# ScalarE takes a group's normalization and row scaling from GpSimd, and an f32 product becomes three f16 matmuls

## Chip, cores and metric

The kernel runs on one core of one Trainium2 chip. The metric is the device time of one execution in microseconds (us). Engine names are those of the profile: PE (TensorE), PEld (its weight loads), ACT (ScalarE), DVE (VectorE), POOL (GpSimd), SP (SyncE, which issues all transfers).

## What is computed

One graph attention layer with a residual and a layer norm. x and the second input are 6144x128 f32, the weight is 128x128 f32, adj is 6144x6144 int32.

```python
anchor = einsum('md,de,ne->mn', x, weight, inp)
scores = where(adj > 0, anchor, -2**32 + 1)
atten  = softmax(scores / 0.07, axis=1)
y      = x + atten @ inp
out    = (y - mean(y)) / sqrt(var(y) + 1e-5)      # over the last axis
```

## The kernel before

The 6144 rows are cut into 12 groups of 512 rows (4 tiles of 128), and the 6144 columns into 3 thirds of 2048. A group with a third is a unit: 36 units of 16 steps, so 48 steps a group. One loop variable t counts steps, and every engine runs its own loop over the same t with its share of the work; what each does at which t is written out by hand in small functions (x_at, q_at, rows_at, o_at). "Step n" below means t modulo 48, counted so that a new group's third unit ends at step 0.

To keep f32 accuracy, an operand of a large product is split into a high and a low f16 half, and the product is three f16 matmuls (high by high, high by low, low by high).

- PE at each step: three score matmuls (L411 to L413) for a 128x512 piece, 20 steps ahead, into one of two double banks S, and three matmuls of the probabilities with the second input (L429 to L431) into O, which are written for an earlier step; at steps 1 and 2 of a unit there are none of the latter, and at steps 15 and 0 twice as many. Every second step it transposes four blocks of probabilities (L388) into one of three banks T, which are taken in turn. A T bank also serves the transposes of x (turn_x, L361, step 17), the product of x with the weight (L369, step 25) and the transposes of the finished O (L395). take_bank waits until the bank's user of three turns ago was read.
- DVE: every second step it adds the mask to two score pieces and keeps the maximum (add_mask, L621), which frees the S bank: a score matmul at step t needs the sum of step t-2. It writes the low half of the transposed probabilities (split_low, L646), the low half of the rows that the DMA transposes (L656, every fourth step: 1, 5, 9, ...), the low half of q (L605, step 25). In steps 5 to 15 behind a group's third unit come row sums (L683 to L691), the merge (L671), the residual (L699) and the statistics (L704, L705); at step 45 the power of two of the next rows of x (L580 to L590).
- ACT: exponentials (L489), high halves (L502, L512), the copies out of O (L519) and of x transposed (copy_xT, L474, both at step 17), the high half of q (L480).
- POOL: two instructions for each half mask (L287, L289); before an odd half it waits for a row_low_ready of DVE's L656. Once a group it scales four tiles of x by a power of two (even_rows, L297) ahead of mask pair 8, and normalizes the group before last (normalize, L304 to L307) ahead of mask pair 2.
- SP, in this order for each mask pair: loads of adj, the transposing DMA of rows; once a group the load of x, which waits for the normalization of three groups back, and the store.

At the start DVE finds the largest magnitudes (L561), from which come the powers of two that scale everything (q_scale, k_scale); between its pieces it writes the low half of q for group 0. At the end POOL takes the root of the last group's variance (root_variance) and DVE normalizes its four tiles (L711), which two stores take out.

Of the kernel before, what the change touches and what calls it, by code (L numbers as in the profile page):

```python
# [9 lines left out]
TINY = 2.0**-40  # L10
PROB_SHIFT = 2.0**14
EXP_BITS = 0x7F800000

# [24 lines left out]
def build(nc, x, adj, inp, weight, out):  # L38
# [41 lines left out]
    with ctx:  # L80
# [25 lines left out]
        x_even = sb("x_even", [P, TILES, D], f32)  # L106
        xT = sb("xT", [P, TILES * P], f32)
        x_mag = sb("x_mag", [P, TILES], f32)
# [9 lines left out]
        ident16 = sb("ident16", [P, P], f16)  # L118
        w_sb = sb("w_sb", [P, D], f32)
        part_mags = sb("part_mags", [P, K_PIECES], f32)  # L120
        mags = sb("mags", [P, P], f32)
# [3 lines left out]
        k_scale = sb("k_scale", [P, 1], f32)  # L125
        q_scale = sb("q_scale", [P, 1], f32)
        e_scale = sb("e_scale", [P, 1], f32)
        o_scale = sb("o_scale", [P, 1], f32)
        half = sb("half", [P, TILES], f32)

        S = [ctx.enter_context(nc.psum_tensor(f"S{b}", [P, 2 * CH], f32)) for b in range(2)]
# [60 lines left out]
        k_by_dve, k_by_act = sem("k_by_dve"), sem("k_by_act")  # L192
        turned, xT_ready, qhigh_set, qlow_set = sem("turned"), sem("xT_ready"), sem("qhigh_set"), sem("qlow_set")
        clamped, mask_ready = sem("clamped"), sem("mask_ready")
# [6 lines left out]
        y_ready, stats_ready, out_ready, stored = sem("y_ready"), sem("stats_ready"), sem("out_ready"), sem("stored")  # L201
        e_ready, rstd_ready, last_ready = sem("e_ready"), sem("rstd_ready"), sem("last_ready")
        dve_step, pool_step = sem("dve_step"), sem("pool_step")
# [15 lines left out]
        def _(sp):  # L219
# [47 lines left out]
            store(GROUPS - 2)  # L267
            for i in range(0, TILES, 2):
                sp.wait_ge(last_ready, i + 2)
                to = out[((GROUPS - 1) * TILES + i) * P:((GROUPS - 1) * TILES + i + 2) * P, :]  # L270
                sp.dma_start(to.rearrange("(t p) d -> p t d", p=P), o_sb[:, i:i + 2]).then_inc(stored, 16)
            sp.wait_ge(stored, 16 * (GROUPS + 1))

        @block.gpsimd
        def _(pool):
            steps = Steps(pool, pool_step)
            nc.gpsimd.memset(ident[:], 0.0).then_inc(zeroed, 1)
            pool.wait_ge(zeroed, 1)
            nc.gpsimd.affine_select(out=ident[:], in_=ident[:], compare_op=ALU.not_equal, fill=1.0, base=0,
                                    pattern=[[-1, P]], channel_multiplier=1).then_inc(ident_ready, 1)  # L280
            steps.done(nc.gpsimd.memset(half[:], -0.5))

            def make_mask(m):
# [7 lines left out]
            def even_rows(g):  # L291
                pool.wait_ge(xres_in[g % X_RING], 16 * (g // X_RING + 1))
                pool.wait_ge(x_rec_ready, g + 1)
                if g:
                    pool.wait_ge(turned, turn_of["x", g - 1] + 1)
                for i in range(TILES):
                    last = nc.gpsimd.tensor_scalar(x_even[:, i], x_res[:, g % X_RING, i], x_rec[:, i:i + 1], 1.0,  # L297
                                                   ALU.mult, ALU.mult)
                last.then_inc(x_even_ready, 1)

            def normalize(g):
                pool.wait_ge(stats_ready, TILES * (g + 1))
                wait(pool, stored, 16 * g)
                steps.done(nc.gpsimd.tensor_scalar(rstd[:], meanvar[:, :, 1], 1.0, EPS, ALU.mult, ALU.add))  # L304
                steps.done(nc.gpsimd.tensor_tensor(rstd[:], rstd[:], half[:], ALU.pow))
                for i in range(TILES):
                    nc.gpsimd.tensor_scalar(o_sb[:, i], x_res[:, g % X_RING, i], meanvar[:, i, 0:1], rstd[:, i:i + 1],  # L307
                                            ALU.subtract, ALU.mult).then_inc(out_ready, 1)
# [18 lines left out]
            normalize(GROUPS - 2)  # L327
            root_variance(GROUPS - 1)

        @block.tensor  # L330
        def _(pe):
# [8 lines left out]
            def take_bank(kind, index):  # L340
# [8 lines left out]
                elif was == "x":  # L349
                    pe.wait_ge(xT_ready, at + 1)  # L350
                elif was == "q":
# [12 lines left out]
            def product_of_x(g):  # L364
                b = take_bank("q", g)
                pe.wait_ge(xT_ready, g + 1)
                if g == 0:
                    pe.wait_ge(w_in, 16)
                nc.tensor.matmul(b[:], w_sb[:], xT[:], start=True, stop=True).then_inc(turned, 1)  # L369

# [89 lines left out]
        def _(act):  # L460
# [8 lines left out]

            def copy_xT(g):  # L470
                act.wait_ge(turned, turn_of["x", g] + 1)
                if g:
                    act.wait_ge(turned, turn_of["q", g - 1] + 1)
                nc.scalar.copy(xT[:], bank("x", g)[:]).then_inc(xT_ready, 1)  # L474

            def q_high(g):
                act.wait_ge(turned, turn_of["q", g] + 1)
                if g >= 2:
                    act.wait_ge(s_ready, THIRDS * STEPS // 2 * (g - 1))
                nc.scalar.activation(qT[0][:, g % 2], bank("q", g)[:], ACT.Copy, scale=q_scale[:]).then_inc(qhigh_set, 1)  # L480

# [38 lines left out]

            copy_xT(0)
            act.wait_ge(scales_ready, 1)
            q_high(0)
            act.wait_ge(scales_ready, 2)
# [5 lines left out]
            for t in range(FIRST, LAST):  # L530
# [4 lines left out]
                if x_at(t) is not None:  # L535
                    copy_xT(x_at(t))
                if q_at(t) is not None:
# [11 lines left out]
                if late == 0 and 0 <= C < N_TILES:  # L549
                    split_rows_high(C)  # L550

        @block.vector
        def _(dve):
# [44 lines left out]
            def copy_k(j):  # L598
                dve.wait_ge(turned, turn_of["k", j] + 1)
                nc.vector.tensor_copy(kT[:, :, j * CH:(j + 1) * CH],  # L600
                                      bank("k", j)[:].bitcast(f16).rearrange("p (h c) -> p h c", h=2)).then_inc(k_by_dve, 1)

            def q_low(g):
                dve.wait_ge(qhigh_set, g + 1)
                nc.vector.scalar_tensor_tensor(out=qT[1][:, g % 2], in0=bank("q", g)[:], scalar=q_scale[:], in1=qT[0][:, g % 2],  # L605
                                               op0=ALU.mult, op1=ALU.subtract).then_inc(qlow_set, 1)
# [99 lines left out]

            def normalize_last():
                dve.wait_ge(rstd_ready, 1)
                dve.wait_ge(stored, 16 * (GROUPS - 1))
                for i in range(TILES):  # L710
                    nc.vector.tensor_scalar(o_sb[:, i], x_res[:, (GROUPS - 1) % X_RING, i], meanvar[:, i, 0:1], rstd[:, i:i + 1],  # L711
# [7 lines left out]
            power_of_two(1)  # L719
            nc.vector.tensor_scalar(q_scale[:], rec[:, 0:1], 2.0**6, None, ALU.mult).then_inc(scales_ready, 1)  # L720
            magnitude(0)
            magnitude(1)
            dve.wait_ge(scales_ready, 1)
            q_low(0)
# [18 lines left out]
            for t in range(FIRST, LAST + STEPS):  # L743
# [64 lines left out]
```

## Time and profile before

| | us |
|---|---|
| median of 3 runs | 966.86 (966.46 to 967.79) |
| profiled execution, its own time | 966.53 |
| its span | 964.7 |
| PE busy | 924.5 (96%) |
| DVE busy | 875.0 (91%) |
| ACT busy | 650.5 (67%) |
| POOL busy | 709.8 (74%) |

The profiled execution's time is 1.8 us longer than its span, which starts with the first and ends with the last instruction or transfer. Shares are of the span. The chain that ended last is 77% PE, 13% DVE and 7% issue. The mean granted TensorE clock is 0.994 of full speed.

### The profile page before, as it was taken

What the parts mean: (1) busy time and instruction counts of PE and PEld (TensorE: products, weight loads), DVE (VectorE), ACT (ScalarE), POOL (GpSimd) and SP (SyncE); (2) the same over time, 40 slices, a digit from 0 to 9 for tenths busy, and PEclk for the clock granted to TensorE, in tenths of its full rate; (3) what the DMA queues carried; (4) which work ended last, traced back from release to release, by engine and by line L of the source; (5) the groups of instructions that cost most, each with busy time, mean ns of one, the idle gap of its engine ahead of it and who ended that gap; (6) DMA issues with size and microseconds to landing.
All of it is one profiled execution on the core that took longest, in us unless ns stands there. A gap on an engine that the chain in (4) does not pass through costs nothing.

```text
span 964.7 us, 15722 instructions
## 1 busy us (share of the span) xinstructions
PE 924.5 (96%) x4926; PEld 508.1 (53%) x4926; DVE 875.0 (91%) x1641; ACT 650.5 (67%) x827; POOL 709.8 (74%) x699
## 2 busy tenths in 40 slices
PE   2789999999999999999999999999999999999995
PEld 1345555555555555555555555555555555555553
DVE  6898899899899899999999999989989989989985
ACT  2676766667666776766776766777666766667772
POOL 2998676976877877877787787687697687787620
PEclk9989999999999999999999999999999999999998
DMA  9699999999999999999999999999999999999953
GB/s 296 195 231 252 264 264 265 237 251 260 237 257 269 242 272 251 253 260 269 258 257 258 259 271 247 253 258 271 268 238 252 268 246 273 264 239 260 201 95 66
DMA packets 360131, 237.03 MB, mean 246 GB/s; under 512 B 304624, under 2 KB 323184, under 8 KB 360048
## 3 DMA queue, kind: packets, MB, share of 16 engines
q1 hardware_dynamic: 360048, 236.03, 101.3%
q8 instruction: 39, 0.64, 0.3%
q14 instruction: 44, 0.36, 0.1%
HBM read 157.35 MB, written 3.15 MB: 166 GB/s over the span
## 4 chain that ended last, share of the span: by engine, by line
PE 77%; DVE 13%; issue 7%; ACT 2%; DMA 0%; DVEq 0%; POOL 0%; POOLq 0%; ACTq 0%; SPq 0%
PE O L429 11%; PE O L431 11%; PE O L430 11%; PE S L411 10%; PE S L413 10%; PE S L412 10%; PE T L388 10%; DVE scores L621 5%; DVE rows L656 3%; DVE acc L671 1%; PE T L395 1%; PE T L369 1%; ACT scores L489 1%; DVE v_low L595 1%; DVE x_res L699 1%
## 5 line engine op out<-in xcount | busy, mean ns | idle before, releaser
L287 POOL TENSOR_SCALAR mask<-adj_sb 128x1024 bf16<-128x1024 int32 x288 | 327.9, 1139 | 179.5 <-DVE rows L656 152.5
L489 ACT ACTIVATE scores<-scores,nbias,e_row 128x2048 f32<-128x2048 f32 x144 | 301.6, 2094 | 149.9 <-DVE nbias L631 149.9
L289 POOL TENSOR_SCALAR mask<-mask 128x1024 bf16<-128x1024 bf16 x288 | 314.5, 1092 | 23.9
L646 DVE SCALAR_TENSOR_TENSOR pT<-T,pT 128x512 f16<-128x512 f32 x288 | 197.6, 686 | 52.5 <-ACT pT L502 47.1
L411 PE MATMUL S<-kT,qT_high 128*128 128x512 f16 x576 | 220.4, 383 | 1.9 <-DVE half_peak L621 1.8
L412 PE MATMUL S<-kT,qT_high 128*128 128x512 f16 x576 | 220.1, 382 | 0.0
L413 PE MATMUL S<-kT,qT_low 128*128 128x512 f16 x576 | 219.8, 382 | 0.0
L429 PE MATMUL O<-pT,v_high 128*128 128x512 f16 x576 | 218.3, 379 | 0.9 <-DVE pT L646 0.6
L431 PE MATMUL O<-pT,v_low 128*128 128x512 f16 x576 | 218.3, 379 | 0.0
L430 PE MATMUL O<-pT,v_high 128*128 128x512 f16 x576 | 218.3, 379 | 0.0
L502 ACT ACTIVATE pT<-T 128x512 f16<-128x512 f32 x288 | 168.3, 584 | 58.9 <-PE T L388 58.9
L656 DVE SCALAR_TENSOR_TENSOR rows<-scores,rows 128x1024 f16<-128x1024 f32 x144 | 186.0, 1292 | 0.0
L621 DVE CUSTOM_DVE_ANT_0 scores<-S,mask,half_peak 128x1024 f32<-128x1024 f32 x144 | 183.7, 1275 | 0.6 <-PE S L413 0.6
L388 PEld LDWEIGHTS T<-ident,scores 128*128 128x128 f32 x1152 | 144.1, 141 | 56.6 <-issue 1.3
L388 PE MATMUL T<-ident,scores 128*128 128x128 f32 x1152 | 173.3, 273 | 0.2 <-ACT scores L489 0.2
L512 ACT ACTIVATE rows<-scores 128x1024 f16<-128x1024 f32 x144 | 150.6, 1046 | 0.0
L621 DVE CUSTOM_DVE_ANT_0 scores<-S,mask,peak 128x1024 f32<-128x1024 f32 x96 | 122.4, 1275 | 0.4 <-PE S L413 0.4
L413 PEld LDWEIGHTS S<-kT,qT_low 128*128 128x128 f16 x576 | 56.7, 99 | 69.1 <-issue 2.0
L429 PEld LDWEIGHTS O<-pT,v_high 128*128 128x128 f16 x576 | 56.4, 98 | 68.1 <-DVE pT L646 0.8
L431 PEld LDWEIGHTS O<-pT,v_low 128*128 128x128 f16 x576 | 56.4, 98 | 68.0
L430 PEld LDWEIGHTS O<-pT,v_high 128*128 128x128 f16 x576 | 56.4, 98 | 66.9
L411 PEld LDWEIGHTS S<-kT,qT_high 128*128 128x128 f16 x576 | 56.7, 99 | 41.7 <-DVE half_peak L621 6.1
(77 smaller groups left out, 587.9 us busy)
## 6 DMA issues: line engine op xcount, KB each, us to landing
adj_sb<-in_adj_dram SPq DMA_DIRECT2D x288, 512.0 KB, 5.0
x_res<-in_x_dram SPq DMA_DIRECT2D x12, 256.0 KB, 3.4
out_dram<-o_sb SPq DMA_DIRECT2D x11, 256.0 KB, 3.3
scores<-in_L_gnn_input_dram SPq DMA_DIRECT2D x3, 768.0 KB, 7.6
pT<-rows SPq DMA_TRANSPOSE x144, 6.9
scores<-in_L_gnn_input_dram SPq DMA_DIRECT2D x1, 512.0 KB, 8.2
scores<-in_L_gnn_input_dram SPq DMA_DIRECT2D x1, 256.0 KB, 6.5
out_dram<-o_sb SPq DMA_DIRECT2D x2, 128.0 KB, 1.8
```

The source lines that it names most:

```text
L287: nc.gpsimd.tensor_scalar(half_mask, adj_sb[:, m % ADJ_RING], 1.0, 0.0, ALU.min, ALU.max).then_inc(clamped, 1)
L289: nc.gpsimd.tensor_scalar(half_mask, half_mask, BIG, -BIG, ALU.mult, ALU.add).then_inc(mask_ready, 1)
L388: last = nc.tensor.transpose(b[:, at:at + P], scores[:, U % 2, D + i, of:of + P], ident[:])
L411: nc.tensor.matmul(b, qT[0][:, g % 2, rows], kT[:, 0, cols], start=True, stop=False)
L412: nc.tensor.matmul(b, qT[0][:, g % 2, rows], kT[:, 1, cols], start=False, stop=False)
L413: last = nc.tensor.matmul(b, qT[1][:, g % 2, rows], kT[:, 0, cols], start=False, stop=True)
L429: nc.tensor.matmul(O[:], v[0][:, n], high, start=(j == 0), stop=False)
L430: nc.tensor.matmul(O[:], v[0][:, n], low, start=False, stop=False)
L431: nc.tensor.matmul(O[:], v[1][:, n], high, start=False, stop=(j == STEPS - 1)).then_inc(pv_done, 1)
L489: nc.scalar.activation(p, p, ACT.Exp, bias=nbias[:, U % 2, i:i + 1], scale=e_row[:, U // THIRDS % 2, i:i + 1], accum_out=sums[:, U % 3, i: ...
L621: nc.vector.tensor_tensor_reduce(out=scores[:, U % 2, i, cols], in0=S[pair % 2][:], in1=mask[:, pair % (2 * TILES)], scale=1.0, scalar=bef ...
L656: nc.vector.scalar_tensor_tensor(out=rows[:, C % ROW_RING, 0:D, 1], in0=scores[:, U % 2, 0:D, j * CH:(j + 1) * CH], scalar=PROB_SHIFT, in1 ...
```

## The change

- even_rows and normalize move from POOL to ACT. The scaling of a group's x stands at ACT's step 6, the four tiles of a normalization one by one at steps 26, 28, 30 and 32. ACT computes out = rstd * y + shift, and POOL, in root_variance ahead of mask pair 0, now gives rstd and shift = -mean * rstd (two more 128x4 instructions).
- In the last group DVE normalizes two tiles and ACT the other two.
- x transposed is scaled by 2^10 and split into f16 halves: the high one by ACT (x_high, in place of copy_xT), the low one by DVE (x_low, new, step 17, ahead of that step's L656). The weight is split once at the start. The product is three f16 matmuls in place of one f32 matmul (which the profile shows as two).
- q's scale becomes a constant in place of a tensor.

```diff
+X_SHIFT, W_SHIFT = 2.0**10, 2.0**10
+Q_SHIFT = 2.0**6 / (X_SHIFT * W_SHIFT)
...
+        def even_at(t):
+            g = (t + 42) // 48
+            return g if (t + 42) % 48 == 0 and 1 <= g < GROUPS else None
+
+        def norm_at(t):
+            g, k = divmod(t - 74, 48)
+            return (g, k // 2) if 0 <= g < GROUPS - 1 and k in (0, 2, 4, 6) else None
...
             def root_variance(g):
                 pool.wait_ge(stats_ready, TILES * (g + 1))
                 steps.done(nc.gpsimd.tensor_scalar(rstd[:], meanvar[:, :, 1], 1.0, EPS, ALU.mult, ALU.add))
-                nc.gpsimd.tensor_tensor(rstd[:], rstd[:], half[:], ALU.pow).then_inc(rstd_ready, 1)
-
-            even_rows(0)
+                steps.done(nc.gpsimd.tensor_tensor(rstd[:], rstd[:], half[:], ALU.pow))
+                steps.done(nc.gpsimd.tensor_tensor(shift[:], meanvar[:, :, 0], rstd[:], ALU.mult))
+                nc.gpsimd.tensor_scalar(shift[:], shift[:], -1.0, 0.0, ALU.mult, ALU.add).then_inc(norm_ready, 1)
+
             for n in range(N_TILES):
-                g, r = divmod(n, THIRDS * TILES)
-                if r == 8 and g + 1 < GROUPS:
-                    even_rows(g + 1)
-                if r == 2 and g >= 2:
-                    normalize(g - 2)
+                if n % (THIRDS * TILES) == 0 and n >= 2 * THIRDS * TILES:
+                    root_variance(n // (THIRDS * TILES) - 2)
...
-                nc.tensor.matmul(b[:], w_sb[:], xT[:], start=True, stop=True).then_inc(turned, 1)
+                nc.tensor.matmul(b[:], w_half[0][:], xT[0][:], start=True, stop=False)
+                nc.tensor.matmul(b[:], w_half[0][:], xT[1][:], start=False, stop=False)
+                nc.tensor.matmul(b[:], w_half[1][:], xT[0][:], start=False, stop=True).then_inc(turned, 1)
...
+            def even_rows(g):
+                act.wait_ge(xres_in[g % X_RING], 16 * (g // X_RING + 1))
+                act.wait_ge(x_rec_ready, g + 1)
...
+                for i in range(TILES):
+                    last = nc.scalar.activation(x_even[:, i], x_res[:, g % X_RING, i], ACT.Copy, scale=x_rec[:, i:i + 1])
+                last.then_inc(x_even_ready, 1)
+
+            def normalize(g, i):
+                act.wait_ge(norm_ready, g + 1)
+                wait(act, stored, 16 * g)
+                nc.scalar.activation(o_sb[:, i], x_res[:, g % X_RING, i], ACT.Identity, bias=shift[:, i:i + 1],
+                                     scale=rstd[:, i:i + 1]).then_inc(out_ready, 1)
...
-                nc.scalar.copy(xT[:], bank("x", g)[:]).then_inc(xT_ready, 1)
+                nc.scalar.activation(xT[0][:], bank("x", g)[:], ACT.Copy, scale=X_SHIFT).then_inc(xhigh_set, 1)
...
+                if even_at(t) is not None:
+                    even_rows(even_at(t))
+                if norm_at(t) is not None:
+                    normalize(*norm_at(t))
...
+            def x_low(g):
+                dve.wait_ge(xhigh_set, g + 1)
...
+                nc.vector.scalar_tensor_tensor(out=xT[1][:], in0=bank("x", g)[:], scalar=X_SHIFT, in1=xT[0][:],
+                                               op0=ALU.mult, op1=ALU.subtract).then_inc(xlow_set, 1)
...
             magnitude(0)
+            x_low(0)
+            dve.wait_ge(whigh_set, 1)
+            nc.vector.scalar_tensor_tensor(out=w_half[1][:], in0=w_sb[:], scalar=w_scale[:], in1=w_half[0][:],
+                                           op0=ALU.mult, op1=ALU.subtract).then_inc(wlow_set, 1)
             magnitude(1)
...
+                if x_at(t) is not None:
+                    x_low(x_at(t))
                 if q_at(t) is not None:
                     q_low(q_at(t))
...
-            normalize_last()
+            normalize_last((0, 1))
```

## Rows read from the trace of the kernel before

**Rows 1.** busy time by engine in one group's stretch: us, then PE, PEld, DVE, ACT, POOL

```profile
323.77:399.53 75.76, 75.56 (x403) 41.46 (x403) 70.63 (x134) 52.59 (x67) 59.11 (x59) 1.00 1.10 252
```

**Rows 2.** chain that ended last, same stretch: start us, us, what

```profile
379.42 0.22 PE S L412
...
399.53 0.86 PE T L369 x2
```

**Rows 3.** timeline of PE, steps 8, 12, 17 and 20

```profile
372.03 0.60 PE L388 MATMUL T<-ident,scores 128*128 128x128 f32 x4
...
372.60 0.39 PE L411 MATMUL S<-kT,qT_high 128*128 128x512 f16 x1
...
378.23 0.60 PE L388 MATMUL T<-ident,scores 128*128 128x128 f32 x4
...
379.03 0.39 PE L411 MATMUL S<-kT,qT_high 128*128 128x512 f16 x1 [0.20 <-DVE half_peak L621]
...
387.68 0.60 PE L361 MATMUL T<-ident,x_even 128*128 128x128 f32 x4
...
391.14 0.60 PE L388 MATMUL T<-ident,scores 128*128 128x128 f32 x4
...
391.58 0.38 PE L411 MATMUL S<-kT,qT_high 128*128 128x512 f16 x1
```

**Rows 4.** timeline of DVE, steps 5 to 18, and step 33

```profile
369.53 0.69 DVE L691 TENSOR_SCALAR rtotal<-rtotal,o_scale 128x4 f32<-128x4 f32 x1
...
377.69 1.27 DVE L621 CUSTOM_DVE_ANT_0 scores<-S,mask,peak 128x1024 f32<-128x1024 f32 x1
...
386.66 0.18 DVE L705 BATCH_NORM_AGGREGATE meanvar<-bn 128x2 f32<-128x6 f32 x1
...
388.74 1.21 DVE L656 SCALAR_TENSOR_TENSOR rows<-scores,rows 128x1024 f16<-128x1024 f32 x1
...
389.87 1.28 DVE L621 CUSTOM_DVE_ANT_0 scores<-S,mask,peak 128x1024 f32<-128x1024 f32 x1
...
413.24 1.85 DVE L656 SCALAR_TENSOR_TENSOR rows<-scores,rows 128x1024 f16<-128x1024 f32 x1
```

**Rows 5.** timeline of POOL in and after that stretch

```profile
361.16 1.41 POOL L297 TENSOR_SCALAR x_even<-x_res,x_rec 128x128 f32<-128x128 f32 x4
...
369.16 1.04 POOL L289 TENSOR_SCALAR mask<-mask 128x1024 bf16<-128x1024 bf16 x1
...
386.55 1.04 POOL L287 TENSOR_SCALAR mask<-adj_sb 128x1024 bf16<-128x1024 int32 x1
...
397.92 0.20 POOL L304 TENSOR_SCALAR rstd<-meanvar 128x4 f32<-128x4 f32 x1
...
399.36 3.13 POOL L307 TENSOR_SCALAR o_sb<-x_res,meanvar,rstd 128x128 f32<-128x128 f32 x4
...
412.98 1.04 POOL L287 TENSOR_SCALAR mask<-adj_sb 128x1024 bf16<-128x1024 int32 x1
```

**Rows 6.** timeline of ACT, steps 9 and 17

```profile
376.14 2.10 ACT L489 ACTIVATE scores<-scores,nbias,e_row 128x2048 f32<-128x2048 f32 x1 [2.88 <-DVE nbias L631]
...
388.36 0.59 ACT L474 COPY xT<-T 128x512 f32<-128x512 f32 x1
```

**Rows 7.** groups by line: busy us, mean ns, idle before

```profile
L646 DVE SCALAR_TENSOR_TENSOR pT<-T,pT 128x512 f16<-128x512 f32 x288 | 197.6, 686 | 52.5 <-ACT pT L502 47.1 <-PE O L431 4.0
...
L496 ACT ACTIVATE shrink<-fall 128x4 f32<-128x4 f32 x24 | 4.5, 189 | 0.0
```

**Rows 8.** timeline of the lead-in

```profile
9.00 2.08 PE L369 MATMUL T<-xT,w_sb 128*128 128x512 f32 x2 [0.68 <-ACT xT L474]
...
9.78 1.75 DVE L561 TENSOR_REDUCE part_mags<-scores 128x1 f32<-128x1536 f32 x1 [0.53 <-DMA scores<-in_L_gnn_input_dram]
...
11.98 0.75 DVE L605 SCALAR_TENSOR_TENSOR qT_low<-T,q_scale,qT_high 128x512 f16<-128x512 f32 x1 [0.45 <-ACT qT_high L480]
```

**Rows 9.** timeline of the end

```profile
961.38 1.11 DVE L711 TENSOR_SCALAR o_sb<-x_res,meanvar,rstd 128x128 f32<-128x128 f32 x4 [1.44 <-POOL rstd L313]
```

More of the change, by code:

```diff
@@ L106, in build @@
         x_even = sb("x_even", [P, TILES, D], f32)
-        xT = sb("xT", [P, TILES * P], f32)
+        xT = [sb(f"xT_{h}", [P, TILES * P], f16) for h in ("high", "low")]
         x_mag = sb("x_mag", [P, TILES], f32)
@@ L119, in build @@
         w_sb = sb("w_sb", [P, D], f32)
+        w_half = [sb(f"w_{h}", [P, D], f16) for h in ("high", "low")]
         part_mags = sb("part_mags", [P, K_PIECES], f32)
@@ L125, in build @@
         k_scale = sb("k_scale", [P, 1], f32)
-        q_scale = sb("q_scale", [P, 1], f32)
+        w_scale = sb("w_scale", [P, 1], f32)
         e_scale = sb("e_scale", [P, 1], f32)
@@ L129, in build @@
         half = sb("half", [P, TILES], f32)
+        shift = sb("shift", [P, TILES], f32)
         S = [ctx.enter_context(nc.psum_tensor(f"S{b}", [P, 2 * CH], f32)) for b in range(2)]
@@ L267, in _ @@
             store(GROUPS - 2)
[L268 to L271, printed above, removed]
+            last = out[(GROUPS - 1) * TILES * P:, :].rearrange("(t p) d -> p t d", p=P)
+            sp.wait_ge(last_ready, 2)
+            sp.dma_start(last[:, 0:2], o_sb[:, 0:2]).then_inc(stored, 16)
+            sp.wait_ge(out_ready, TILES * (GROUPS - 1) + 2)
+            sp.dma_start(last[:, 2:4], o_sb[:, 2:4]).then_inc(stored, 16)
             sp.wait_ge(stored, 16 * (GROUPS + 1))
@@ L289, in make_mask @@
                 nc.gpsimd.tensor_scalar(half_mask, half_mask, BIG, -BIG, ALU.mult, ALU.add).then_inc(mask_ready, 1)
[L291 to L308, printed above, removed]
             def root_variance(g):
@@ L326, in _ @@
                 make_mask(2 * n + 1)
-            normalize(GROUPS - 2)
+            root_variance(GROUPS - 2)
             root_variance(GROUPS - 1)
@@ L349, in take_bank @@
                 elif was == "x":
-                    pe.wait_ge(xT_ready, at + 1)
+                    pe.wait_ge(xlow_set, at + 1)
                 elif was == "q":
@@ L468, in copy_k, with x_high @@
                                bank("k", j)[:].bitcast(f16).rearrange("p (h c) -> p h c", h=2)).then_inc(k_by_act, 1)
-            def copy_xT(g):
+            def even_rows(g):
+                act.wait_ge(xres_in[g % X_RING], 16 * (g // X_RING + 1))
+                act.wait_ge(x_rec_ready, g + 1)
+                if g:
+                    act.wait_ge(turned, turn_of["x", g - 1] + 1)
+                for i in range(TILES):
[6 more added lines that the diff above has]
+                                     scale=rstd[:, i:i + 1]).then_inc(out_ready, 1)
+            def x_high(g):
                 act.wait_ge(turned, turn_of["x", g] + 1)
@@ L479, in q_high @@
                     act.wait_ge(s_ready, THIRDS * STEPS // 2 * (g - 1))
-                nc.scalar.activation(qT[0][:, g % 2], bank("q", g)[:], ACT.Copy, scale=q_scale[:]).then_inc(qhigh_set, 1)
+                nc.scalar.activation(qT[0][:, g % 2], bank("q", g)[:], ACT.Copy, scale=Q_SHIFT).then_inc(qhigh_set, 1)
             def exponentials(n):
@@ L519, in copy_o @@
                 nc.scalar.copy(oT[:], O[:]).then_inc(oT_ready, 1)
-            copy_xT(0)
+            even_rows(0)
+            x_high(0)
             act.wait_ge(scales_ready, 1)
+            nc.scalar.activation(w_half[0][:], w_sb[:], ACT.Copy, scale=w_scale[:]).then_inc(whigh_set, 1)
             q_high(0)
@@ L535, in _ @@
                 if x_at(t) is not None:
-                    copy_xT(x_at(t))
+                    x_high(x_at(t))
                 if q_at(t) is not None:
@@ L601, in copy_k @@
                                       bank("k", j)[:].bitcast(f16).rearrange("p (h c) -> p h c", h=2)).then_inc(k_by_dve, 1)
+            def x_low(g):
+                dve.wait_ge(xhigh_set, g + 1)
+                if g:
+                    dve.wait_ge(turned, turn_of["q", g - 1] + 1)
+                nc.vector.scalar_tensor_tensor(out=xT[1][:], in0=bank("x", g)[:], scalar=X_SHIFT, in1=xT[0][:],
+                                               op0=ALU.mult, op1=ALU.subtract).then_inc(xlow_set, 1)
             def q_low(g):
                 dve.wait_ge(qhigh_set, g + 1)
-                nc.vector.scalar_tensor_tensor(out=qT[1][:, g % 2], in0=bank("q", g)[:], scalar=q_scale[:], in1=qT[0][:, g % 2],
+                nc.vector.scalar_tensor_tensor(out=qT[1][:, g % 2], in0=bank("q", g)[:], scalar=Q_SHIFT, in1=qT[0][:, g % 2],
                                                op0=ALU.mult, op1=ALU.subtract).then_inc(qlow_set, 1)
@@ L705, in statistics, with normalize_last @@
                 nc.vector.bn_aggr(meanvar[:, i], bn[:, i]).then_inc(stats_ready, 1)
-            def normalize_last():
-                dve.wait_ge(rstd_ready, 1)
+            def normalize_last(tiles):
+                dve.wait_ge(norm_ready, GROUPS)
                 dve.wait_ge(stored, 16 * (GROUPS - 1))
-                for i in range(TILES):
+                for i in tiles:
                     nc.vector.tensor_scalar(o_sb[:, i], x_res[:, (GROUPS - 1) % X_RING, i], meanvar[:, i, 0:1], rstd[:, i:i + 1],
```

14 lines of the change are left out of this document (8 added, 6 removed).

## The prediction

> **What bounds the kernel now.** I read the busy time by stretch first, then the chain that ended last, then the timelines of the engines one by one. In a group's stretch of 75.76 us TensorE (PE) is busy 75.56, VectorE (DVE) 70.63, GpSimd (POOL) 59.11 and ScalarE (ACT) 52.59 [rows 1]; nine groups in the middle look alike. So PE is nearly full, DVE has 5 us left, ACT 23. The reader should take two things from the chain: a 128x512 f16 matmul costs PE 0.22 us, the f32 product of x 0.86 [rows 2].
>
> The busy figure hides PE's waits, since the ends of matmuls are modelled. I took them from starts. Four transposes take 0.44 us before the next score matmul may start (391.14 to 391.58). At step 8 they begin at 372.03, and the score matmul at 372.60, 0.13 late; at step 12 378.23 and 379.03, 0.37 late [rows 3]. (Steps are the loop's t modulo 48.) Both times it is the score bank that DVE must free: the score matmul of step t needs the masked sum of step t-2, and starts 1.34 us after it starts (377.69 to 379.03) [rows 3, 4]. So 0.50 us of each group is a PE wait on DVE. From step 2 to 17 DVE has no gap: the third unit's sums, merge, residual and statistics are there.
>
> Part of this queue is not DVE's work. L691, on 128x4, takes 0.69 us and ends at 370.22, just when POOL's mask instruction ends (369.16 + 1.04 = 370.20) [rows 4, 5]. L656, normally 1.21 us, takes 1.85 where it started at 413.24 and POOL was in an instruction until 414.02 [rows 4, 5]: it waited for that end, and needed 1.07 more. L646, of 128x512 from PSUM, has a mean of 686 ns [rows 7], with nothing of this kind. The Trainium skill, GPSIMD Engine Reference, "Key points", says that GpSimd shares its SBUF interfaces with VectorE and contends with two-port modes and with instructions of two SBUF inputs. The trace agrees for L656 and L691; by the page the new x_low, with one input in PSUM, is free of it and the sum stays; were it held as L656 is, up to 1.0 us a group would come on top.
>
> **The change part by part, for one group.**
>
> Product: 0.86 us becomes three f16 passes, 3 x 0.22 = 0.65 [rows 2]: -0.21 us on a full PE. The wait for x_low is eight steps old by then, so it costs nothing there. Eleven groups: -2.3.
>
> x_low: in step 17 DVE gets a 128x512 instruction ahead of L656. No trace row has it; bounds are 0.6 us (L646's form, 686 ns less the 0.08 by which neighbours overlap) and 0.75 (q_low) [rows 7, 8]. I take 0.61, the nearest form. It cannot start before ACT has written the high half: 388.36 + 0.59 = 388.95 [rows 6]. Before, L656 started at 388.74, the masked sum 1.13 later, at 389.87 [rows 4]. Now: 388.98 + 0.61 = 389.59 for L656, 390.72 for the masked sum, 392.06 for PE's score matmul of step 20, which started at 391.58 [rows 3]. That is a new PE wait of 0.48. It is anchored to PE itself (from the transposes of x at 387.68 through ACT's two copies to DVE and back), so that an earlier DVE doesn't remove it. After it split_low and the next sum are late by 0.4, with slack enough, and the wait for q_high at step 25 takes the rest. The x bank is needed at step 22, five steps later.
>
> POOL: it loses 1.41 us for the even rows, just ahead of steps 4 to 12, and 3.13 us for the four tiles at 399.36 [rows 5]. What that gives: after the even rows no wait stands before POOL's next four mask instructions. They then end near 368.9 instead of 370.20, and L691 at 369.53 finds the port free (-0.46); the small sum before it waits some 0.2 less. A DVE that is 0.67 us earlier makes the 0.50 of PE waits vanish. -0.50 in nine groups and 0.3 to 0.5 in the others: -5.0. Bounds: 0 (POOL's phase stays, or L656 of step 1 is held by it for longer than DVE's gap behind it) and 0.50, since no more wait is there to win. I take 0.50.
>
> POOL's new root_variance now sits ahead of the mask at 386.55. It must wait for the last statistics, 386.84 [rows 4], and takes 1.44 us for the sum and the power (397.92 to 399.36) [rows 5], and 0.28 each for the two new 128x4 instructions. For these the bounds are 0.20 (L304) and 1.0, the power's share of those 1.44; the plain multiply is nearest to L304. So the mask starts 2.0 us after the statistics, at 388.9, or in the new frame (DVE 0.67, PE 0.50 earlier) near 388.3, and runs to 389.3. L656 comes at 389.1 and waits 0.2 for that end, which costs 0.07 over a free start. New PE wait then: 0.55 in place of 0.48. x 11 = +6.1. Bounds 0.48 and, if the next POOL instruction gets in ahead of L656, about 1.5.
>
> ACT: even rows, four of 128x128 at step 6; the tiles one by one at steps 26 to 32. Between 189 ns for 128x4 [rows 7] and 0.59 for 128x512 [rows 6] I take 0.3 us each, so 2.4 us a group on an engine with 23 idle. The even rows stand behind split_high and ahead of the rows for the transposing DMA and the exponential of step 9, which waited 2.88 us for its bias [rows 6]. They are hidden; without that cover they would cost 1.2 us a group. x_high takes the place of a copy of the same size. The transpose queue of SP waits mostly for PE, and the x load that waits for the tiles comes some 3 us after step 32; nothing.
>
> Lead-in: DVE is the chain there. Before, magnitude 1 waited 0.53 us for data until 9.78 and q_low started at 11.98 [rows 8]. Now x_low (0.61) and w_low (128x128, about 0.3; 0.2 to 0.6) fill that wait and 0.35 more; PE starts at 10.2. At the low clock level, at which the f32 product took 2.08 [rows 8], where it costs 0.86 in a group, a pass takes twice its 0.22, so three take 1.3, and 1.5 with the fill. With q_high q_low starts near 12.5: +0.5 (0.1 to 1.2).
>
> End: DVE waited 1.44 us for POOL until 961.38 [rows 9]. Two more POOL instructions: +0.56 (0.4 to 2.1). ACT does two of the tiles meanwhile, but the two stores leave 0.5 apart as before: +0.55.
>
> **Sum.** -2.3 - 5.0 + 6.1 + 0.5 + 0.55 = -0.15 us. Against the profiled execution's own 966.53 (span 964.7) this gives 966.4; the median of the runs, 966.86, lies 0.3 above, so I say 966.7. Within 0.2%, 1.9 us, is about what a measurement of this kernel can't tell from no change.
>
> **Rivals.**
> 1. *Slower: POOL gets in ahead of L656 at step 17.* The margin is only 0.3 us. For it: POOL arrives there 2 us later than before and no longer idles. Against: the sum above. It decides when root_variance takes under 1.7 us or over 2.7. Then L656 waits up to a whole mask instruction, about +0.9 in eleven groups: 976.
> 2. *Slower: DVE's port waits stay.* Then the 0.50 isn't won back and the new wait comes on top: 966.7 + 5.0 = 971.7. For it: phases between two engines shift easily. Against: POOL has 1.4 us less to do before a fixed meeting point.
> 3. *Faster: the new wait of step 20 doesn't come*, because DVE absorbs x_low. Then only the gains are left: 966.7 - 6.1 = 960.6. Against: the chain in step 17 is counted from PE's own start.
> 4. *The move to ACT brings table loads or delays exponentials.* Priced from the rows: more than the 23 us that ACT idles in a group [rows 1] would have to go first, then all of the rest counts. The Trainium skill, ScalarE: Activation LUTs, "Table sets: the hidden batching unit", says that identity and copy are in every table set; by it no load comes and this rival falls. No row of before shows the identity function, so a small chance stays.
>
> **Chances.** Forecast case 0.42 (its own range 964.0 to 969.5: within 0.2% 0.30, slower 0.07, faster 0.05). Rival 1 0.14, rival 2 0.19, rival 3 0.14, rival 4 and waits that I don't see 0.11 (faster 0.05, same 0.03, slower 0.03). Faster 0.24, same 0.33, slower 0.43. The range takes in rivals 2 and 3 and leaves out rival 1: 960.3 to 973.5, about 0.82.
>
> **What the profile of the changed kernel would show.** Right: L691's successor at 0.2 us instead of 0.69; score matmuls of steps 8 and 12 that follow the transposes by 0.44; one of step 20 about 0.55 late; the product at 0.65; a group's period near 75.6. Wrong: a mean of the DVE row instruction L656 well over 1.3 us (rival 1), small DVE instructions still at 0.6 (rival 2), no wait at step 20 (rival 3), or ACT waited for by PE.

## The result, and the profile after

The change made the kernel slower. Median of four runs 973.32 us (972.31 to 973.47) against 966.96 (966.46 to 967.79) for the kernel before: a ratio of 1.0062, 95% interval 1.0047 to 1.0077. The profiled execution of the changed kernel took 972.31 us with a span of 970.4, against 966.53 and 964.7 before. The forecast was 966.7, within 0.2%. The time went clearly up where no change was forecast, and what happened is the mechanism that stood there as rival 1, with a chance of 0.14. The range, 960.3 to 973.5, was meant to leave rival 1 out. That 973.32 still lies in it, by 0.2 us, is luck: rival 1 came at a smaller price than given there.

In the changed kernel the score matmuls are L406 to L408, the transposes into T L383, the transposes of x L354, the product L362 to L364; DVE's masked sum is L646, split_low L671, the row instruction (before: L656) L681, the small sums of step 5 L708 to L716, the statistics L729 and L730, x_low L625, w_low L749; POOL's masks are L301 and L303, root_variance L307 to L310.

Busy time of the same group's stretch as in [rows 1], from product to product (columns as there):

```profile
325.35:401.63 76.28, 75.22 (x405) 41.47 (x404) 70.63 (x135) 55.36 (x75) 51.71 (x52) 1.00 1.05 256
```

The group takes 0.52 us more, although PE has 0.34 us less to do, DVE's busy sum is the same, POOL's 7.4 us less. No engine got more work on the path: a wait did this. The view of PE's waits (engine, line, what it waited for: us in all, times, longest) names it:

```profile
PE S L406 <- DVE half_peak L646: 11.0, 11, 1.1
```

PE's timeline shows where. In a row: start, us, engine, line, instruction, idle time before it.

```profile
373.56 0.60 PE L383 MATMUL T<-ident,scores 128*128 128x128 f32 x4
374.00 0.38 PE L406 MATMUL S<-kT,qT_high 128*128 128x512 f16 x1
...
379.61 0.60 PE L383 MATMUL T<-ident,scores 128*128 128x128 f32 x4
...
380.05 0.38 PE L406 MATMUL S<-kT,qT_high 128*128 128x512 f16 x1
...
388.69 0.60 PE L354 MATMUL T<-ident,x_even 128*128 128x128 f32 x4
...
392.16 0.60 PE L383 MATMUL T<-ident,scores 128*128 128x128 f32 x4
...
393.82 0.39 PE L406 MATMUL S<-kT,qT_high 128*128 128x512 f16 x1 [1.06 <-DVE half_peak L646]
```

These answer to [rows 3]. At steps 8 and 12 the score matmul now follows its transposes by 0.44, the undisturbed distance: both waits are gone. At step 20 it follows by 1.66, so it is 1.22 late, where 0.55 was forecast.

DVE's timeline, against [rows 4]:

```profile
369.96 0.15 DVE L708 SCALAR_TENSOR_TENSOR total<-total,shrink 128x4 f32<-128x4 f32 x1
...
370.56 0.23 DVE L716 TENSOR_SCALAR rtotal<-rtotal,o_scale 128x4 f32<-128x4 f32 x1
...
387.22 0.18 DVE L730 BATCH_NORM_AGGREGATE meanvar<-bn 128x2 f32<-128x6 f32 x1
...
390.01 0.69 DVE L625 SCALAR_TENSOR_TENSOR xT_low<-T,xT_high 128x512 f16<-128x512 f32 x1 [0.62 <-ACT xT_high L484]
390.62 1.94 DVE L681 SCALAR_TENSOR_TENSOR rows<-scores,rows 128x1024 f16<-128x1024 f32 x1
392.49 1.27 DVE L646 CUSTOM_DVE_ANT_0 scores<-S,mask,peak 128x1024 f32<-128x1024 f32 x1
```

And POOL's:

```profile
387.49 0.20 POOL L307 TENSOR_SCALAR rstd<-meanvar 128x4 f32<-128x4 f32 x1 [0.44 <-DVE meanvar L730]
387.77 1.02 POOL L308 TENSOR_TENSOR rstd<-rstd,half 128x4 f32<-128x4 f32 x1
388.87 0.20 POOL L309 TENSOR_TENSOR shift<-meanvar,rstd 128x4 f32<-128x4 f32 x1
389.16 0.20 POOL L310 TENSOR_SCALAR shift<-shift 128x4 f32<-128x4 f32 x1
389.32 1.04 POOL L301 TENSOR_SCALAR mask<-adj_sb 128x1024 bf16<-128x1024 int32 x1
390.44 1.05 POOL L303 TENSOR_SCALAR mask<-mask 128x1024 bf16<-128x1024 bf16 x1
```

Read the two together. The row instruction L681 comes up at 390.62. The second mask instruction began 0.18 us earlier, at 390.44, and ends at 391.49. L681 ends at 392.56 = 391.49 + 1.07: it waited for POOL's end, just as in the case at 413.24 of [rows 4]. PE gets the masked sum behind it 0.72 us later than it would have.

Where the time went, from the starts of x's copy on ACT (the row of step 17, once a group):

| us | before | after |
|---|---|---|
| lead-in and group 0: first such copy (group 1) at | 85.55 | 84.98 |
| first period, group 1 to 2 | 75.56 | 75.54 |
| each of the next nine, mean | 75.75 | 76.28 |
| last copy to the end of the span | 121.8 | 123.4 |

Nine times 0.52 is +4.7, the last stretch +1.6, the lead-in -0.6, together +5.7: the difference of the spans. The last stretch holds one more wait of step 20 (+1.22), one more product (-0.21) and the later end (+0.53, below). The +0.52 is -0.21 for the product, -0.50 for the waits of steps 8 and 12, and +1.22 for the wait of step 20.

### The profile page after: what moved, and what is told of

It reads as the page before. It is cut to its first block, busy times and chain, and to the rows that moved or that the text cites. A ratio compares the mean times of both kernels' runs of the same rounds, so it can differ in the third digit from the quotient of the medians.

```text
span 970.4 us, 15826 instructions
## 1 busy us (share of the span) xinstructions
PE 917.2 (95%) x4938; PEld 506.3 (52%) x4938; DVE 875.7 (90%) x1652; ACT 683.0 (70%) x922; POOL 629.3 (65%) x631
## 4 chain that ended last, share of the span: by engine, by line
PE 88%; DVE 7%; issue 2%; ACT 1%; DMA 0%; POOL 0%; ACTq 0%; DVEq 0%; SPq 0%; POOLq 0%
PE O L424 12%; PE O L426 12%; PE O L425 12%; PE S L406 12%; PE S L407 12%; PE T L383 12%; PE S L408 12%; DVE rows L681 3%; DVE scores L646 2%; PE T L390 2%; ACT xT_high L484 1%; PE T L371 1%; DVE v_low L613 1%; DVE part_mags L579 0%; DMA x_res<-in_x_dram 0%
## 5 line engine op out<-in xcount | busy, mean ns | idle before, releaser
L301 POOL TENSOR_SCALAR mask<-adj_sb 128x1024 bf16<-128x1024 int32 x288 | 304.1, 1056 | 263.4 <-DVE rows L681 232.5
L303 POOL TENSOR_SCALAR mask<-mask 128x1024 bf16<-128x1024 bf16 x288 | 305.5, 1061 | 23.7
L671 DVE SCALAR_TENSOR_TENSOR pT<-T,pT 128x512 f16<-128x512 f32 x288 | 197.6, 686 | 54.6 <-ACT pT L512 50.4
L406 PE MATMUL S<-kT,qT_high 128*128 128x512 f16 x576 | 219.2, 381 | 11.0 <-DVE half_peak L646 11.0
L408 PE MATMUL S<-kT,qT_low 128*128 128x512 f16 x576 | 218.6, 380 | 0.0
L681 DVE SCALAR_TENSOR_TENSOR rows<-scores,rows 128x1024 f16<-128x1024 f32 x144 | 190.4, 1322 | 0.0
L646 DVE CUSTOM_DVE_ANT_0 scores<-S,mask,half_peak 128x1024 f32<-128x1024 f32 x144 | 183.6, 1275 | 0.0
L383 PE MATMUL T<-ident,scores 128*128 128x128 f32 x1152 | 172.9, 273 | 1.5 <-ACT scores L499 1.5
L383 PEld LDWEIGHTS T<-ident,scores 128*128 128x128 f32 x1152 | 143.8, 141 | 57.8 <-issue 2.7
L646 DVE CUSTOM_DVE_ANT_0 scores<-S,mask,peak 128x1024 f32<-128x1024 f32 x96 | 122.4, 1275 | 0.5 <-PE S L408 0.4
L408 PEld LDWEIGHTS S<-kT,qT_low 128*128 128x128 f16 x576 | 56.5, 98 | 68.4 <-issue 0.8
L406 PEld LDWEIGHTS S<-kT,qT_high 128*128 128x128 f16 x576 | 56.5, 98 | 47.1 <-DVE half_peak L646 13.6
```

The lines of the kernel that those rows point to most:

```text
L383: last = nc.tensor.transpose(b[:, at:at + P], scores[:, U % 2, D + i, of:of + P], ident[:])
L406: nc.tensor.matmul(b, qT[0][:, g % 2, rows], kT[:, 0, cols], start=True, stop=False)
L408: last = nc.tensor.matmul(b, qT[1][:, g % 2, rows], kT[:, 0, cols], start=False, stop=True)
L646: nc.vector.tensor_tensor_reduce(out=scores[:, U % 2, i, cols], in0=S[pair % 2][:], in1=mask[:, pair % (2 * TILES)], scale=1.0, scalar=bef ...
L681: nc.vector.scalar_tensor_tensor(out=rows[:, C % ROW_RING, 0:D, 1], in0=scores[:, U % 2, 0:D, j * CH:(j + 1) * CH], scalar=PROB_SHIFT, in1 ...
```

## The experiments

All times are medians; intervals are those of the ratio to the kernel before, run on the same chip. That kernel's median there lay between 966.70 and 966.96, so differences between experiments are good to some 0.3 us. "Period" is the mean of the nine inner groups as in the table above. Unless it says otherwise, an edit is one of the changed kernel; the diffs are cut to the lines that matter. Two theories stood for the loss: the clash of L681 with POOL's second mask instruction at step 17 is most of it, or it lies with the new instruction x_low as such or with the moves to ACT, wherever POOL's instructions fall.

**e_late_root: root_variance one mask pair later.** From the changed kernel:

```diff
-                if n % (THIRDS * TILES) == 0 and n >= 2 * THIRDS * TILES:
+                if n % (THIRDS * TILES) == 1 and n >= 2 * THIRDS * TILES:
                     root_variance(n // (THIRDS * TILES) - 2)
```

> The changed kernel with POOL's root_variance one mask pair later (pair 1 instead of pair 0), so that POOL is idle when DVE's row instruction L681 of step 17 starts. Theory A (of the 1.22 us that PE waits at step 20, 0.48 come from x_low's place behind ScalarE and 0.74 from a POOL mask instruction that starts 0.2 us ahead of L681): the wait falls to about 0.5, L681 of step 17 to 1.21 us, the time by 0.74 in ten groups, to about 966 us. Rival B (POOL is a bystander, the whole 1.2 comes from x_low and ScalarE): no change, 973 us.

966.06 us, ratio 0.999 (0.9981 to 1.0), period 75.55. DVE and PE at steps 17 and 20:

```profile
387.77 0.69 DVE L625 SCALAR_TENSOR_TENSOR xT_low<-T,xT_high 128x512 f16<-128x512 f32 x1 [0.61 <-ACT xT_high L484]
388.37 1.22 DVE L681 SCALAR_TENSOR_TENSOR rows<-scores,rows 128x1024 f16<-128x1024 f32 x1
...
389.91 0.60 PE L383 MATMUL T<-ident,scores 128*128 128x128 f32 x4
...
390.85 0.39 PE L406 MATMUL S<-kT,qT_high 128*128 128x512 f16 x1 [0.34 <-DVE half_peak L646]
```

L681 is back at 1.22 us and the matmul of step 20 is 0.94 - 0.44 = 0.50 late. So 0.72 of the 1.22 was the clash, and 0.50 is x_low in the queue, which was the forecast's 0.48.

**e_pad1 and e_pad3: one, and three, idle 128x4 instructions more in root_variance.** POOL gets more to do in the changed kernel, and nothing else differs. The diff is e_pad1's; e_pad3 has range(3):

```diff
                 nc.gpsimd.tensor_scalar(shift[:], shift[:], -1.0, 0.0, ALU.mult, ALU.add).then_inc(norm_ready, 1)
+                for _ in range(1):
+                    steps.done(nc.gpsimd.tensor_scalar(pad[:], half[:], 1.0, 0.0, ALU.mult, ALU.add))
```

> The changed kernel with one more 128x4 instruction on POOL at the end of root_variance (0.28 us of additional work a group). Theory A: POOL's first mask instruction now starts at 0.28 later and is the one that L681 meets at its end, instead of the second at its start: L681 waits about nothing, PE's wait falls from 1.2 to about 0.5, the time falls by 7 us to about 966 although POOL works more. Rival D (more POOL work ahead of the masks costs time, or is hidden): 973 to 976.

965.63 us, ratio 0.9994 (0.9984 to 1.0003), period 75.55. One more instruction of 0.28 us on POOL makes the kernel 7.7 us faster than the changed one (0.73 in a period). POOL and DVE at step 17:

```profile
387.57 0.20 POOL L313 TENSOR_SCALAR pad<-half 128x4 f32<-128x4 f32 x1
387.85 1.04 POOL L302 TENSOR_SCALAR mask<-adj_sb 128x1024 bf16<-128x1024 int32 x1
388.97 2.01 POOL L304 TENSOR_SCALAR mask<-mask 128x1024 bf16<-128x1024 bf16 x1
...
388.86 1.22 DVE L684 SCALAR_TENSOR_TENSOR rows<-scores,rows 128x1024 f16<-128x1024 f32 x1
```

Now DVE's row instruction (here L684) starts 0.11 us before POOL's second mask instruction, takes its usual 1.22, and it is POOL that is held: 2.01 in place of 1.05. POOL has time to spare there, DVE has none.

> As with one additional POOL instruction, but three (0.84 us a group). Theory A: the first mask instruction runs from 0.46 us before L681 to 0.58 after its start, L681 takes about 1.65 us, PE waits 0.95: some 3 us less than the changed kernel, about 970. Rival D: 973 to 982.

969.63 us, ratio 1.004 (1.0026 to 1.0054), period 75.97:

```profile
389.53 1.64 DVE L684 SCALAR_TENSOR_TENSOR rows<-scores,rows 128x1024 f16<-128x1024 f32 x1
...
391.07 0.60 PE L386 MATMUL T<-ident,scores 128*128 128x128 f32 x4
...
392.43 0.39 PE L409 MATMUL S<-kT,qT_high 128*128 128x512 f16 x1 [0.76 <-DVE half_peak L649]
```

Here the first mask instruction runs until 390.09 and L684 ends 1.08 after that. The hold is 0.42 (1.64 - 1.22), the matmul 0.92 late: 0.50 + 0.42. The three kernels that differ only in POOL's 0, 0.28 or 0.84 us thus take 973.3, 965.6 and 969.6: the time doesn't follow POOL's work but where its instructions' edges lie against one instruction of DVE.

**e_late_low: x_low two steps later, behind the instruction that PE needs.**

```diff
-                if x_at(t) is not None:
-                    x_low(x_at(t))
...
                     split_rows_low(C)
+                if x_at(t - 2) is not None:
+                    x_low(x_at(t - 2))
```

> The changed kernel with x_low at DVE's step 19 instead of 17. DVE has the same work. Theory A: the wait for x_high and x_low go behind the masked sum of step 18, L681 starts at once after the bias, and PE's wait at step 20 falls from 1.2 us to 0.1 or less: 11 x 1.1 to 1.2 = 12 to 13 us less, about 960.5. Rival C (DVE has simply more to do in a group, 0.6 us, and passes it on wherever it stands): no change, 973.

959.75 us, ratio 0.9931 (0.9916 to 0.9946), period 75.04.

```profile
386.45 1.21 DVE L681 SCALAR_TENSOR_TENSOR rows<-scores,rows 128x1024 f16<-128x1024 f32 x1
387.58 1.28 DVE L646 CUSTOM_DVE_ANT_0 scores<-S,mask,peak 128x1024 f32<-128x1024 f32 x1
...
386.46 2.10 POOL L301 TENSOR_SCALAR mask<-adj_sb 128x1024 bf16<-128x1024 int32 x1
...
389.70 0.69 DVE L671 SCALAR_TENSOR_TENSOR pT<-T,pT 128x512 f16<-128x512 f32 x1 [0.83 <-ACT pT L512]
390.31 0.68 DVE L625 SCALAR_TENSOR_TENSOR xT_low<-T,xT_high 128x512 f16<-128x512 f32 x1
...
389.29 0.60 PE L383 MATMUL T<-ident,scores 128*128 128x128 f32 x4
389.73 0.38 PE L406 MATMUL S<-kT,qT_high 128*128 128x512 f16 x1
```

The row instruction no longer waits for ACT's high half, and x_low stands in a stretch where DVE waits for ACT anyway. The matmul of step 20 follows by 0.44; all of the 1.22 is gone, and the period is 75.75 - 0.21 - 0.50 = 75.04, as the terms say. This is the lowest median, 0.7% below the kernel before with the same instructions as the slower one.

The edit took away both parts, and the second by a hair: POOL's mask instruction starts 0.01 us behind L681 (0.01 to 0.03 in ten groups), and it is POOL that is held, 2.10 in place of 1.04. Had POOL been first, L681 would have waited for its end; by the rows that is some 0.9 us, and the matmul of step 20 has some 0.8 to spare. So this place of x_low makes the clash cheap besides (an estimate; no run shows it).

**e_both: both edits together,** e_late_root's and e_late_low's.

```diff
+                if n % (THIRDS * TILES) == 1 and n >= 2 * THIRDS * TILES:
...
+                if x_at(t - 2) is not None:
+                    x_low(x_at(t - 2))
```

> The changed kernel with x_low at step 19 and root_variance one mask pair later. Theory A: -0.21 and -0.50 a group and nothing in their place: about 0.1 us a group better at most than x_low at step 19 alone (959.75), 958.5 to 959.8. A period of 75.05 us.

959.86 us, ratio 0.9931 (0.9916 to 0.9946), period 75.03, no different from e_late_low. With x_low out of the way nothing is left at step 17 for the later root_variance to win. But POOL's mask instruction here ends 0.01 to 0.03 us before L681 starts, where in e_late_low one begins 0.01 us behind it. Were it a little late, L681 would wait for that little and not for most of an instruction (an estimate; no run shows it).

**e_both_warm: e_both with an early one-column copy on ACT besides,** which loads the function table in idle time.

```diff
+            act.wait_ge(ident_ready, 1)
+            nc.scalar.copy(warm[:], ident[:, 0:1])
             even_rows(0)
```

> As the one before it, with a copy of one column on ScalarE ahead of even_rows(0), so that the table load of 1.28 us is done before the powers of two are there. If the lead-in's chain passes it on, 1.2 us less (957.5); if PE's clock, which rises at a time of its own in the lead-in, or DVE's wait for data takes it up, no change.

960.18 us, ratio 0.993 (0.9913 to 0.9946): no difference from e_both. ACT's high half of x starts 1.12 us earlier and DVE's q_low 0.65 (12.60 for 13.25). Then a small DVE copy falls into a mask instruction of POOL and takes 1.02, where it took 0.23 in e_both:

```profile
18.02 1.05 POOL L304 TENSOR_SCALAR mask<-mask 128x1024 bf16<-128x1024 bf16 x1
18.13 1.02 DVE L591 COPY pow<-pow 128x126 f32<-128x126 f32 x1
```

The first score matmul starts at 28.07, in e_both at 27.95: the gain is gone, and the last 0.8 of it went to the same kind of clash.

**e_moves: only the moves from POOL to ACT,** with the f32 product kept (the diff is against the kernel before).

```diff
+            def even_rows(g):
+                act.wait_ge(xres_in[g % X_RING], 16 * (g // X_RING + 1))
...
+                if n % (THIRDS * TILES) == 0 and n >= 2 * THIRDS * TILES:
+                    root_variance(n // (THIRDS * TILES) - 2)
```

> Only the moves from POOL to ScalarE, with the f32 product of before (no x_low, no weight halves). Theory A: the 0.5 us a group that PE waited for DVE at steps 8 and 12 is gone (DVE's small sums find POOL idle), PE's product stays at 0.86, no wait above 0.1 us at step 20, the end is 0.56 later: 966.7 - 5.0 + 0.6, with 1 us more or less in the lead-in, 962 to 963.5. Rival (the moves help nothing or ScalarE's new work costs): 967 or more.

962.0 us, ratio 0.995 (0.9936 to 0.9965), period 75.24, no wait of PE on a masked sum in the inner groups. The moves by themselves give the forecast 0.50 a group and cost only some 0.6 us at the end. Alone they bring no loss; but the mask instruction that L681 meets in the changed kernel stands where it does because of them.

**e_product: only the f16 product,** on the kernel before.

```diff
-                nc.tensor.matmul(b[:], w_sb[:], xT[:], start=True, stop=True).then_inc(turned, 1)
+                nc.tensor.matmul(b[:], w_half[0][:], xT[0][:], start=True, stop=False)
...
+                if x_at(t) is not None:
+                    x_low(x_at(t))
```

> Only the product as three f16 matmuls, on the kernel before (POOL keeps even_rows and normalize). Theory A: -0.21 us a group from the product, the waits of steps 8 and 12 stay at 0.5, a new wait of 0.48 comes at step 20 as x_low stands ahead of the rows, with POOL idle there: +0.27 a group, +3, and up to 1 in the lead-in: 969.5 to 971. Rival (the product gains and x_low is hidden): 964.

972.75 us, ratio 1.006 (1.0045 to 1.0075), period 76.35. That is nearly as slow as the whole change and 1.75 us above the upper end of what I had expected (969.5 to 971). Step 17 is as in e_late_root, for POOL has nothing between masks there and is idle. But DVE at steps 5 and 17, and PE at step 8, show:

```profile
370.67 0.94 DVE L697 SCALAR_TENSOR_TENSOR total<-total,shrink 128x4 f32<-128x4 f32 x1
...
372.06 0.69 DVE L705 TENSOR_SCALAR rtotal<-rtotal,o_scale 128x4 f32<-128x4 f32 x1
...
392.13 1.22 DVE L670 SCALAR_TENSOR_TENSOR rows<-scores,rows 128x1024 f16<-128x1024 f32 x1
...
374.27 0.60 PE L394 MATMUL T<-ident,scores 128*128 128x128 f32 x4
...
375.13 0.39 PE L417 MATMUL S<-kT,qT_high 128*128 128x512 f16 x1 [0.26 <-DVE half_peak L635]
```

The first small sum takes 0.94, where before it took 0.65. The waits of steps 8 and 12 are 0.42 and 0.35, together 0.77 in place of 0.50. The period is 75.75 - 0.21 + 0.50 + 0.27 = 76.31, measured 76.35. That the product alone makes DVE's hold by POOL 0.29 us longer is what I had missed; the hold is measured, how the shift behind it comes about in the group is not shown.

**e_even and e_norm: the two moves apart,** each alone on the kernel before.

```diff
+            def even_rows(g):
+                act.wait_ge(xres_in[g % X_RING], 16 * (g // X_RING + 1))
...
+                if even_at(t) is not None:
+                    even_rows(even_at(t))
```

> The kernel before with only even_rows on ScalarE (1.41 us a group off POOL, just ahead of DVE's steps 4 to 12). Theory A as predicted (the 0.50 us a group of PE's waits at steps 8 and 12 goes with the even rows alone, since POOL is then through before L691): period 75.25 instead of 75.75, about 961.5. Rival E (the normalization, 3.1 us a group earlier in the group, is what moves POOL's phase there): 75.75, 966.7.

962.24 us, ratio 0.9951 (0.9937 to 0.9966), period 75.25 (the diff above): the even rows alone give the whole 0.50.

```diff
+            def normalize(g, i):
+                act.wait_ge(norm_ready, g + 1)
...
+                if norm_at(t) is not None:
+                    normalize(*norm_at(t))
```

> The kernel before with only the normalization on ScalarE, even_rows on POOL. Theory A as predicted: the port waits of DVE's small sums at step 5 stay, period 75.7, about 966.7 plus 0.6 at the end. Rival E: they go with the normalization, period 75.25, 962.

965.67 us, ratio 0.9987 (0.9978 to 0.9997), period 75.57: 0.18 a group, a value that no theory had. The even rows still stand on POOL; DVE and POOL at step 5:

```profile
366.35 1.04 POOL L293 TENSOR_SCALAR mask<-adj_sb 128x1024 bf16<-128x1024 int32 x1
367.48 1.05 POOL L295 TENSOR_SCALAR mask<-mask 128x1024 bf16<-128x1024 bf16 x1
...
367.60 0.93 DVE L694 SCALAR_TENSOR_TENSOR total<-total,sums 128x4 f32<-128x4 f32 x1
...
368.78 0.23 DVE L700 TENSOR_SCALAR rtotal<-rtotal,o_scale 128x4 f32<-128x4 f32 x1
```

Of the two holds in this row of small sums one is left, now on L694, which waits until 368.53. The wait of step 8 is gone, 0.31 of step 12's stays.

**e_product_late: the f16 product with x_low two steps later,** on the kernel before.

```diff
+                nc.tensor.matmul(b[:], w_half[0][:], xT[0][:], start=True, stop=False)
...
+                if x_at(t - 2) is not None:
+                    x_low(x_at(t - 2))
```

> The kernel before with only the f16 product, and x_low at DVE's step 19. Theory A: -0.21 a group and no wait at step 20, the waits of steps 8 and 12 stay (0.50 as before, or 0.77 as with the product alone at step 17): period 75.55 to 75.8, 964.4 to 967.5; the late place alone takes 0.5 us a group off the 76.35 of the product alone.

967.82 us, ratio 1.0006 (0.9997 to 1.0016), period 75.90: 0.1 above my upper bound for the period and 0.3 above that for the time. Against e_product the place of x_low is worth 0.45 a group, and the wait of step 20 is gone. Those of steps 8 and 12 are 0.49 and 0.35, so the -0.21 of the product is more than eaten by POOL's phase as long as the even rows stay with it.

What the runs settle: of the 1.22 us at step 20 the place of x_low costs 0.50 and the clash 0.72, both in step 17. In the changed kernel the loss needs both the queue and the clash: without the clash (e_late_root, e_pad1) it is as fast as before, and with x_low out of the queue (e_late_low) faster. The parts don't add up to the whole: in the period the moves give -0.51 and the product +0.60, together +0.09, and the whole change has +0.52. By the terms the rest is +0.72 for the clash, which neither part has alone, and -0.27 for the longer holds of e_product, which go with the even rows. What stays open is how POOL's phase at step 5 depends on the product.

## Why the forecast was wrong, step by step

- *The bound* (PE full but for 0.50 us of waits on DVE, part of which is POOL's doing): right. e_even shows that taking the even rows off POOL wins exactly these 0.50.
- *Product, -0.21*: right. The starts of L362 to L364 are 0.22 apart, and the terms of e_late_low's period close with it.
- *x_low's cost and place*: right. It starts 1.32 us after the transposes of x began (forecast 1.30), L681 1.93 after (1.91). Without a clash that makes 0.50 (forecast 0.48).
- *POOL and the step 5*: the direction and the 0.50 were right, the size of DVE's gain was not. The forecast let L691 lose its hold and the first small sum "some 0.2", 0.67 in all. Both holds went wholly: 0.65 became 0.15 and 0.69 became 0.23, 0.96 in all. PE gained no more from it, as it had no more wait to lose, so DVE ran 0.3 us further ahead.
- *root_variance, the step that failed*: "L656 comes at 389.1 and waits 0.2 for that end", the wait of step 20 taken at 0.55 and measured at 1.22. The statistics end 1.29 us before the transposes of x, where the forecast's numbers give 1.01, and the two masks start 0.28 earlier against x_low for it. root_variance and the mask's start took 1.92 in place of 2.0. Another 0.13 was lost in the forecast's own sum: 386.84 + 2.0 - 0.67 is 388.17, not "near 388.3". Its margin was thus 0.2 and not 0.3, and 0.2 - 0.28 - 0.08 is -0.16, near the measured -0.18. The forecast held that rival 1 decides below 1.7 us of root_variance; by the clock of DVE's real gain, 1.92 less 0.28 is 1.64. Rival 1's mechanism came true, at +0.67 over the forecast's 0.55 in ten groups (group 1, which has no root_variance there, waits only 0.5) where 0.9 in eleven had been priced: 973.3 and not 976.
- The sign hung on a difference of two sums, each of several terms, and a margin of 0.3 us: less than the error of one of them (0.67 for 0.96). A chance of 0.14 was too small for that. The rival had also been checked only against POOL's own length, not against an earlier DVE, though the forecast itself makes DVE earlier. The forecast's own chances had slower at 0.43 and no change at 0.33, so its point, 966.7, was not its likeliest direction. The sign that it named for rival 1, a mean of the row instruction well over 1.3 us, would also have missed it: the mean is 1.32, before 1.29, as only one in twelve of these instructions is the one of step 17.
- *Rival 2 and 3*: rival 2 fell, the small instructions are at 0.15 and 0.23. Rival 3's mechanism (no wait at step 20) didn't come by itself, but its time, 960.6, is what e_late_low gives by one moved call: 959.75.
- *ACT*: hidden, right, though dearer than the 0.3 us taken. The four even rows take 1.27 us, one tile of a normalization 0.48 on average, and the exponential of step 9 still waits for its bias, 1.36 us in place of 2.88 [rows 6]:

```profile
372.65 1.27 ACT L471 ACTIVATE x_even<-x_res,x_rec 128x128 f32<-128x128 f32 x4
...
376.72 2.09 ACT L499 ACTIVATE scores<-scores,nbias,e_row 128x2048 f32<-128x2048 f32 x1 [1.36 <-DVE nbias L656]
```

- *Table loads*: the trace has one, as before; identity and copy bring no second. But it moved, which the forecast had not priced: from 0.72, where it lay in idle time, to 5.71, behind the wait of ACT's first instruction.

```profile
5.71 1.28 ACT L471 ACT_TABLE_LOAD   x1 [5.71 <-DVE x_rec L602]
...
13.32 0.69 DVE L630 SCALAR_TENSOR_TENSOR qT_low<-T,qT_high 128x512 f16<-128x512 f32 x1 [0.59 <-ACT qT_high L490]
```

- *Lead-in, +0.5*: wrong in both halves. q_low starts 1.34 us later [rows 8], not 0.5. Yet group 1 reaches its copy of x 0.57 us earlier. Part of that is PE's clock. Its matmuls of 512 columns go from a pitch of 0.43 us to 0.22, that is from 1.2 to 2.4 GHz, here:

```profile
28.70 0.50 PE L407 MATMUL S<-kT,qT_high 128*128 128x512 f16 x1
29.04 0.38 PE L408 MATMUL S<-kT,qT_low 128*128 128x512 f16 x1
```

and in the kernel before here:

```profile
30.52 0.59 PE L412 MATMUL S<-kT,qT_high 128*128 128x512 f16 x1
30.94 0.38 PE L413 MATMUL S<-kT,qT_low 128*128 128x512 f16 x1
```

  The rise comes 1.8 us sooner, which saves 0.9 at half the pitch. (The granted clock in the profile reads 1.00 all through this stretch, so I go by the pitch.) Before it, from 26 to 27, PE was busy 0.79 us in the changed kernel and 0.32 in the other; from 24 to 26 it was 1.32 and 1.82. Which of these moved the rise, no run shows. The changed kernel's first score matmul is 0.74 us later than before, its fifth 0.38 earlier. The remaining 0.2 comes in a second stretch at a pitch of 0.43, in which the kernel before runs from 58.3 to 61.6 and the changed one from 57.0 to 59.7. Over all kernels run the lead-in's difference lies between -0.8 and +0.8.
- *End, +0.55*: right. DVE's wait for POOL is 1.97 in place of 1.44 [rows 9], so +0.53:

```profile
967.05 0.60 DVE L736 TENSOR_SCALAR o_sb<-x_res,meanvar,rstd 128x128 f32<-128x128 f32 x2 [1.97 <-POOL shift L310]
```

## What to carry to other kernels

Put an instruction that waits for another engine behind the one that the bottleneck needs, not ahead of it: two steps of one call were worth some 1.3% here. Where two engines share a port, draw the edges of both for the critical instruction, and move both by everything else the change does before you call a margin safe; a margin smaller than the error of the sums is even odds. And run such a change in its parts too: the whole was 0.6% slower and the product alone as well, while the moves alone were 0.5% faster, so the parts don't simply add. A meeting that is won by 0.01 us, as in e_late_low, can be lost after the next edit; look at it again then.

## What the runs showed of the hardware

- Some DVE instructions and a POOL instruction that reads SBUF don't share: whichever starts first runs at its own speed, the other waits for its end. In these traces it is so for the row instruction and the small sums, which read two SBUF operands, and for the copy of 128x126 in e_both_warm, which reads one and took 1.02 in place of 0.23. DVE's row instruction is 1.22 alone and 1.94, 1.64 or 1.85 behind POOL's; POOL's mask is 1.05 alone and 2.01 or 2.10 behind DVE's; a sum over 128x4 is 0.15 alone and up to 0.94. The Trainium skill, SBUF — State Buffer, "SBUF: two separate sides", calls the shared pair an exclusive lock that the first holds for its whole instruction; the trace agrees in both directions. x_low, with one input in PSUM, ran at 0.69 inside POOL's mask, as the forecast had it.
- A shorter or longer neighbour can move the time either way: 0.28 us more on POOL in each group gave 7.7 us back.
- The automatic table load stands behind the wait of the instruction that it serves (5.71 us in place of 0.72), so that moving a waiting instruction to the head of ScalarE's queue delays it. Loading it early made the kernel no faster here (e_both_warm).
